# Node features loaded in two parts from another queue and split amid the first codes; extra selects moved one step ahead and their folds one step behind

### What is the reference?

```python
# layer 0: mask = adj != 0
vals = jnp.max(jnp.where(mrows[:, :, None], X[None, :, :], neg), axis=1)
x = _layernorm(x + jnp.where(has_nbr[:, None], vals, 0), axis=-1)
# layer 1
h = x @ W
e = leaky_relu((h @ a_src)[:, None] + (h @ a_dst)[None, :], 0.2)
valid = (adj > 0) & (h.sum(axis=1) != 0)[None, :]
att = where(valid, softmax(where(valid, e, NEG), axis=1), 0)
L = valid.sum(axis=1)
attention = where(att >= THR, att, 0) * L[:, None]   # rows with top <= THR become 0
x = _layernorm(x + elu(h + attention @ h), axis=-1)
```

### What was edited?

In the set-up, the 13 loads of x move from SyncE's queue to ScalarE's, and each is made as two transfers, of partitions 1 to 112 and 113 to 127. The split of x into parts is placed amid the codes of the first two groups on ScalarE, and VectorE makes its third part one group later than the first subtraction. VectorE, not GpSimd, fills row 0 of `x_all`, and the fill of `adj_b` covers one column of each block instead of all. In the loop, `sel_x` has one buffer for each block; the first extra select of a step is made at the end of the step before (in the same group), its gather stays at the end of the step and its fold comes after pair 0 of the next step, where the further rounds follow too; TensorE gathers the further rounds after the pairs of the next step.

```diff
-        sel_x = sb0("sel_x", [P, CHUNK], BF16)
+        sel_x = sb0("sel_x", [P, BLOCKS, CHUNK], BF16)
...
-            for g in range(GROUPS):
-                sp.dma_start(x_all[1:P, g * BLOCKS:(g + 1) * BLOCKS, :],
-                             x[START[g]:START[g] + GCOLS, :].rearrange("(b p) f -> p b f", p=BJ)
-                             ).then_inc(x_loaded[g], 16)
...
-            step(pool.memset(adj_b[:, :, :, :, :], 1.0))
+            step(pool.memset(adj_b[:, :, :, :, 0:1], 1.0))
...
             step(pool.memset(big[:, :], BIG))
             pool.memset(half[:, :], BIG / 2).then_inc(const_ready, 1)
-            pool.memset(x_all[0:1, :, :], FAR).then_inc(row_clear, 1)
...
+            for g in range(GROUPS):
+                rows = x[START[g]:START[g] + GCOLS, :].rearrange("(b p) f -> p b f", p=BJ)
+                for a, b in ((1, 113), (113, P)):
+                    act.dma_start(x_all[a:b, g * BLOCKS:(g + 1) * BLOCKS, :], rows[a - 1:b - 1, :, :]
+                                  ).then_inc(x_loaded[g], 16)
             act.wait_ge(const_ready, 1)
...
+            act.wait_ge(row_clear, 1)
+
+            def high_part(g):
+                blocks = slice(g * BLOCKS, (g + 1) * BLOCKS)
+                act.wait_ge(x_loaded[g], 32)
+                act.activation(parts[:, 0, blocks, :], x_all[:, blocks, :], ACT.Copy).then_inc(hi_ready, 1)
+
+            def middle_part(g):
+                blocks = slice(g * BLOCKS, (g + 1) * BLOCKS)
+                act.wait_ge(rest_ready, g + 1)
+                act.activation(parts[:, 1, blocks, :], x_all[:, blocks, :], ACT.Copy).then_inc(mid_ready, 1)
+
+            split = 0
             for g in range(2):
                 for t in range(TILES):
                     convert(g, g, t)
                 for q in range(BLOCKS):
                     take_transposed(g * BLOCKS + q, g * BLOCKS + q)
+                    high_part(split)
                     take_code(g * BLOCKS + q, g, q)
+                    if split > 0:
+                        middle_part(split - 1)
+                    split += 1
             for t in range(TILES):
                 convert(2, 2, t)
+            for g in range(split, GROUPS):
+                high_part(g)
+                middle_part(g - 1)
+            middle_part(GROUPS - 1)
             sum_excess(0)
             make_fields(0)
             pack_fields(0, three_apart[0])
-            for g in range(GROUPS):
-                blocks = slice(g * BLOCKS, (g + 1) * BLOCKS)
-                act.wait_ge(x_loaded[g], 16)
-                act.wait_ge(row_clear, 1)
-                act.activation(parts[:, 0, blocks, :], x_all[:, blocks, :], ACT.Copy).then_inc(hi_ready, 1)
-                act.wait_ge(rest_ready, g + 1)
-                act.activation(parts[:, 1, blocks, :], x_all[:, blocks, :], ACT.Copy).then_inc(mid_ready, 1)
             act.wait_ge(gone_step, 6)
             act.wait_ge(mid_ready, GROUPS)
             act.activation(parts[0:1, 1, :, :], gone_b[:, 1, :].unsqueeze(1).broadcast_to([1, NBLK, F]), ACT.Copy
...
-            def gather_extra(slot, blk):
-                pe.wait_ge(x_sel, slot + 1)
-                gather(ps_x[:, :], blk, sel_x[:, :]).then_inc(x_gathered, 1)
+            firsts = pe.alloc_register("pe_firsts")
+            laters = pe.alloc_register("pe_laters")
+            for counter in (slots, firsts, laters):
+                pe.reg_mov(counter, 1)
+
+            def gather_first(g, k):
+
+                nth = pe.snap(firsts, min_val=1, max_val=MAX_SLOTS)
+                kept = pe.snap(slots, min_val=1, max_val=MAX_SLOTS)
+                pe.wait_ge(x_first, nth)
+                pe.wait_ge(x_maxed, kept)
+                carry(pe)
+                gather(ps_x[:, :], g * BLOCKS + k, sel_x[:, k, :]).then_inc(x_gathered, 1)
+                pe.reg_add(firsts, firsts, 1)
+                pe.reg_add(slots, slots, 1)
+
+            def gather_more(more, g, k):
+
+                with pe.If(more > 1):
+                    rounds = rounds_of(pe, more)
+                    with pe.Fori(1, rounds):
+                        nth = pe.snap(laters, min_val=1, max_val=MAX_SLOTS)
+                        pe.wait_ge(x_sel, nth)
+                        carry(pe)
+                        gather(ps_x[:, :], g * BLOCKS + k, sel_x[:, k, :]).then_inc(x_gathered, 1)
+                        pe.reg_add(laters, laters, 1)
+                        pe.reg_add(slots, slots, 1)
             for g in range(2):
...
                             for q in (2 * p, 2 * p + 1):
                                 last = gather(ps_g[:, q, :], g * BLOCKS + q, picked[:, q, :])
                             last.then_inc(pair_done[p], 1)
+                        if j > 0:
+                            gather_more(*late)
                         ranks(b + 2 * BLOCKS, ga, k)
                         pe.wait_ge(solo_kept, b + 1)
                         gather(ps_g[:, 4, :], g * BLOCKS + 4, picked[:, 4, :]).then_inc(solo_done, 1)
                         more = more_of(pe, word, k)
                         with pe.If(more > 0):
-                            rounds = rounds_of(pe, more)
-                            base = pe.snap(slots, min_val=0, max_val=MAX_SLOTS)
-                            with pe.Fori(0, rounds) as e:
-                                gather_extra(base + e, g * BLOCKS + k)
-                            pe.reg_add(slots, slots, rounds)
+                            gather_first(g, k)
+                        late = (more, g, k)
+                        if j == CU - 1:
+                            gather_more(*late)
...
+            dve.memset(x_all[0:1, :, :], FAR).then_inc(row_clear, 1)
+            dve.wait_ge(row_clear, 1)
...
-            dve.wait_ge(row_clear, 1)
+
+            def last_part(g):
+                blocks = slice(g * BLOCKS, (g + 1) * BLOCKS)
+                dve.wait_ge(rest_ready, g + 1)
+                dve.wait_ge(mid_ready, g + 1)
+                dve.tensor_tensor(parts[:, 2, blocks, :], x_all[:, blocks, :], parts[:, 1, blocks, :], ALU.subtract
+                                  ).then_inc(last_ready, 1)
             for g in range(GROUPS):
                 blocks = slice(g * BLOCKS, (g + 1) * BLOCKS)
-                dve.wait_ge(x_loaded[g], 16)
+                dve.wait_ge(x_loaded[g], 32)
                 dve.tensor_reduce(low_g[:, g, :], x_all[:, blocks, :].rearrange("p b f -> p f b"), AX_X, ALU.min
                                   ).then_inc(lo_ready, 1)
-                dve.wait_ge(lo_ready, 2 * g + 1)
...
                 dve.wait_ge(hi_ready, g + 1)
                 dve.tensor_tensor(x_all[:, blocks, :], x_all[:, blocks, :], parts[:, 0, blocks, :], ALU.subtract
                                   ).then_inc(rest_ready, 1)
-                dve.wait_ge(mid_ready, g + 1)
-                dve.tensor_tensor(parts[:, 2, blocks, :], x_all[:, blocks, :], parts[:, 1, blocks, :], ALU.subtract
-                                  ).then_inc(lo_ready, 1)
+                if g > 0:
+                    last_part(g - 1)
+            last_part(GROUPS - 1)
             dve.tensor_reduce(low_p[:, :], low_g[:, :, :].rearrange("p g f -> p f g"), AX_X, ALU.min
...
-            def select_extra(slot, q, k):
-                dve.tensor_scalar(sel_x[:, :], code[:, slot, q, :],
-                                  cap_k[:, bass.ds(k + PICKS, 1)], code_k[:, bass.ds(k + PICKS, 1)],
-                                  ALU.min, ALU.is_equal).then_inc(x_sel, 1)
-
-            def keep_extra(slot, b):
-                dve.wait_ge(x_gathered, slot + 1)
+            def select_first(slot, q):
+                dve.tensor_scalar(sel_x[:, q, :], code[:, slot, q, :], cap_k[:, PICKS:PICKS + 1], 128.0 - PICKS,
+                                  ALU.min, ALU.is_equal).then_inc(x_first, 1)
+
+            def keep_extra(nth, b):
+                dve.wait_ge(x_gathered, nth)
                 dve.wait_ge(pair_kept[0], b + 2)
                 dve.tensor_tensor(best[:, 0, :], best[:, 0, :], ps_x[:, :], ALU.max).then_inc(x_maxed, 1)
-                dve.wait_ge(x_maxed, slot + 1)
+                dve.wait_ge(x_maxed, nth + 1)
                 carry(dve)
+
+            def keep_extras(more, slot, q, b):
+                with dve.If(more > 0):
+                    rounds = rounds_of(dve, more)
+                    base = dve.snap(slots, min_val=1, max_val=MAX_SLOTS)
+                    keep_extra(base, b)
+                    with dve.If(rounds > 1):
+                        with dve.Fori(1, rounds) as e:
+                            dve.tensor_scalar(sel_x[:, q, :], code[:, slot, q, :],
+                                              cap_k[:, bass.ds(e + PICKS, 1)], code_k[:, bass.ds(e + PICKS, 1)],
+                                              ALU.min, ALU.is_equal).then_inc(x_sel, 1)
+                            keep_extra(base + e, b)
+                    dve.reg_add(slots, slots, rounds)
...
                     for k in range(PICKS):
```

(47 more changed lines are left out.)

### Where does the old version spend its time?

The page is one execution under the profiler, slowest core; times in us unless marked ns, Lnnn a source line. Parts: engine busy times, 40 slices in busy tenths (PEclk is TensorE's granted clock), DMA queues, the critical chain, the costliest instruction groups (busy, mean ns, idle before and its releaser), DMA issues.

```text
span 7402.0 us, 124139 instructions
## 1 busy us (share of the span) xinstructions
PE 5921.7 (80%) x34583; PEld 3537.8 (48%) x34583; DVE 6151.9 (83%) x7120; ACT 4925.3 (67%) x7980; POOL 19.0 (0%) x35
## 2 busy tenths in 40 slices
PE   0399998998898988998999889886576777777676
PEld 0144443444444443444444444443576666766666
DVE  0598887888888988998888888884898989899897
ACT  0477675766666766776767666662777777777776
POOL 1000000000000000000000000000000000000000
PEclk9999999999999999999999999997788898889898
DMA  0233332333333333332333333321212121212212
GB/s 28 63 97 92 89 92 75 92 92 85 86 88 85 97 86 84 96 99 80 94 89 97 83 86 89 86 78 46 68 60 63 61 62 60 64 61 62 62 60 60
DMA packets 311003, 573.63 MB, mean 77 GB/s; under 512 B 34956, under 2 KB 168800, under 8 KB 310128
## 3 DMA queue, kind: packets, MB, share of 16 engines
q1 hardware_dynamic: 310256, 565.24, 26.7%
HBM read 422.60 MB, written 141.43 MB: 76 GB/s over the span
## 4 chain that ended last, share of the span: by engine, by line
PE 36%; DVE 29%; issue 24%; DVEq 4%; ACT 4%; SPq 3%; DMA 1%; ACTq 0%
PE ps L650 26%; DVE best L846 7%; DVE wts L990 4%; PE ps L765 3%; DVE wts L1025 3%; DVE best L854 3%; SPq L280 2%; DVE sel_all L835 2%; DVE best L864 2%; DVE wts L995 2%; PE ps L757 2%; ACT pen L546 2%; ACT wts L540 2%; PE ps L641 2%; PE ps L632 2%
## 5 line engine op out<-in xcount | busy, mean ns | idle before, releaser
L650 PE MATMUL ps<-sel_all,parts 128*128 128x512 bf16 x15600 | 3826.2, 386 | 189.9 <-DVE best L846 171.0
L846 DVE TENSOR_TENSOR best<-best,ps 128x1024 f32<-128x1024 f32 x2048 | 2477.0, 1216 | 378.2 <-issue 196.0
L650 PEld LDWEIGHTS ps<-sel_all,parts 128*128 128x128 bf16 x15600 | 1478.1, 99 | 1930.8 <-issue 235.7
L435 ACT ACTIVATE code<-ps 128x512 bf16<-128x512 f32 x1050 | 623.9, 594 | 1114.2 <-PE ps L641 1106.7
L757 PE MATMUL ps<-identf,wts 128*128 128x128 f32 x4096 | 593.0, 296 | 676.0 <-DVE wts L1025 674.7
L765 PE MATMUL ps<-hid,wT 128*128 128x128 f32 x8192 | 1059.2, 288 | 1.9 <-ACT wT L560 1.1
L765 PEld LDWEIGHTS ps<-hid,wT 128*128 128x128 f32 x8192 | 1027.3, 205 | 5.9 <-ACT wT L560 5.7
L430 ACT ACTIVATE adj_t<-ps 128x512 bf16<-128x512 bf16 x1050 | 614.6, 585 | 369.6 <-PE ps L632 369.6
L757 PEld LDWEIGHTS ps<-identf,wts 128*128 128x128 f32 x4096 | 504.8, 153 | 717.0 <-DVE wts L1025 610.1
L418 ACT ACTIVATE adj_b<-adj_i 128x635 bf16<-128x635 int32 x844 | 615.2, 729 | 180.7 <-DMA adj_i<-in_adj 170.8
L560 ACT ACTIVATE wT<-ps 128x1024 f32<-128x1024 f32 x512 | 521.3, 1020 | 320.0 <-PE ps L765 283.4
(11 more groups left out here) (133 smaller groups left out, 2860.4 us busy)
## 6 DMA issues: line engine op xcount, KB each, us to landing
adj_i<-in_adj SPq DMA_DIRECT2D x848, 317.5 KB, 3.3
pen_scratch<-pen_o SPq DMA_DIRECT2D x844, 158.8 KB, 3.3
pen<-pen_scratch SPq DMA_DIRECT2D x256, 512.0 KB, 3.8
x_all<-in_x SPq DMA_DIRECT2D x13, 317.5 KB
m_x<-in_x SPq DMA_DIRECT2D x16, 256.0 KB, 2.6
dcol<-d_scratch SPq DMA_DIRECT2D x1, 4096.0 KB, 12.3
out_x<-x_all SPq DMA_DIRECT2D x4, 1024.0 KB, 7.5
counts<-code SPq DMA_DIRECT2D x209, 5.0 KB
```

Of the source, the lines that this page charges most:

```text
L650: last = pe.matmul(dst, parts[:, part, blk, :], picked, start=(part == 0), stop=(part == 2))
L846: dve.tensor_tensor(acc, acc, got, ALU.max).then_inc(pair_kept[p], 1)
```

### How long did it take before?

| what | value |
|---|---|
| time, median of 3 (lowest to highest) | 7399.26 us (7398.52 to 7400.27) |
| the profiled execution's own time | 7404.13 us |
| its span | 7402.0 us, mean granted clock 0.932 |
| busy in the span: PE, DVE, ACT | 80%, 83%, 67% |
| set-up, up to the first select of the loop (0 to about 298 us) | between 100 and 195 us no engine is busy and the mean DMA share is 0.07 |
| layer-0 loop, stretch 350 to 5000 us (4650 us) | PE 4210.77 us, DVE 4015.80 us, ACT 3145.11 us busy; granted clock 0.97 |
| layer 1, stretch 5400 to 5600 us (200 us) | PE 144.61 us, DVE 180.38 us busy; granted clock 0.87 |
| chain of waits that ended last | PE 36%, DVE 29%, issue 24%, DVEq 4%, ACT 4%, SPq 3% |

### What was predicted before the run?

The prediction took SyncE's queue to bound the set-up and TensorE and VectorE to be near full in the loop. It summed 7399 - 203 (set-up) - 110 (loop) = 7086 us, 8 in 10 between 7005 and 7185 us.

### What happened to the run time?

New time over old: 0.9591, so faster.

| what | before | after |
|---|---|---|
| time, median (lowest to highest) | 7398.89 us (7395.31 to 7400.27, 4 runs) | 7096.31 us (7090.82 to 7101.77, 4 runs) |
| span of the profiled execution | 7402.0 us | 7089.1 us |
| first select of the layer-0 loop | 297.97 us | 92.86 us |
| loop, from there to the start of the last write of the maxima | 4670.6 us | 4558.9 us |
| PE, DVE, ACT busy | 80%, 83%, 67% | 82%, 87%, 69% |

The ratio is 0.9591 (95% interval 0.9579 to 0.9603): 302.6 us less by the medians, 312.9 us less by the two profiled spans. Of the 312.9 us the set-up has 205.1 us and the loop 111.7 us; what follows the loop gave back 4 us. The loop's 111.7 us hold some scatter: the old loop took 4670.6 us in the trace of the kernel before and 4663.5 us in the trace of a kernel with only the new set-up.

A forecast was written before the change was run, and what follows sets the result against it.

The forecast's parts named there:

- The set-up's sum: Set-up before the layer-0 loop: 170 + 29 + 9 - 5 = 203 us saved.
- 170 us for the wait: Set-up: ScalarE's 170.3 us idle behind the twelve loads of x in SyncE's queue goes.
- 29 us for the split put amid the codes: Set-up: ten of 13 groups' split go amid the codes, three stay bare; about 29 of 46.7 us saved.
- 9 us for the counts beside it: Set-up: the 9 us of counts between codes and split now run beside the split.
- 5 us taken off because ScalarE first issues the transfers: Set-up: issuing 26 transfers ahead of its work starts ScalarE about 5 us later.
- The loop's term: Layer-0 loop: only waits can be won, about 0.3 of 373.6 us, so 110 us saved.
- The factor 0.3: Loop: share expected to be won of TensorE's 177.6 us select waits plus VectorE's 196.0 us issue gaps.
- The first: Loop: further rounds stay serial, but TensorE has the next pairs behind it; no size of its own within the 110 us.
- The second reason: Loop: register work meets running instructions more often, against VectorE's 196.0 us of issue gaps; no separate size.
- The forecast that in the loop only waits can be won: Loop: TensorE and VectorE are both near full, so only their waits, 177.6 and 196.0 us, can shrink.
- The way named for slower: Loop: added branch in 1040 steps shows as 1.26 us in one of four, 328 us, ending at 7524 us; slower: 0.02.

### Why was the prediction right, and where a step of it missed?

The change took 302.6 us off 7398.89 us, and its main cause is the load of x in the set-up. Made whole, on 127 partitions, each of its 13 transfers took about 15 us (twelve held SyncE's queue for 180.5 us), and ScalarE waited 170.3 us for the adjacency behind them. Made as 112 and 15 partitions in the same queue, with nothing else changed, 26 transfers were issued in 17.25 us and the kernel took 7231.33 us, 166.6 us less. Moved whole to ScalarE's queue, they held that engine until 183.6 us instead, and the kernel took 7390.0 us, no gain. So it is the shape of the transfer that brings the gain. An order that lets the adjacency of group 1 go ahead of the whole loads was not tried. By these traces it could not have reached as far: whole loads hold a queue for about 183 us, and 15.75 us of work need all of x before the loop can start, about 199 us together by this estimate, where the two transfers alone let it start at 127.44 us. The mean DMA share of 0.07 while these loads ran is about one of 16 engines, and that agrees with the Trainium skill, "DMA: Bandwidth & Descriptors", section "Why a DMA increments its semaphore by 16 and not by 1": a transfer uses as many DMA engines, up to 16, as divide its outer sizes evenly, one for 127 partitions.

The set-up's sum was 203 us: 170 us for the wait, 29 us for the split put amid the codes, 9 us for the counts beside it, and 5 us taken off because ScalarE first issues the transfers. With the whole new set-up and the old loop the kernel took 7191.21 us, 206.7 us less; by the traces the loop starts 205.1 us sooner. The terms were near too. ScalarE's wait of 170.3 us for the adjacency went. The split after the codes shrank by 37.9 us, from 46.7 to 8.8 us, and cost 4.8 us back amid the codes (the codes of a group took 14.3 us on ScalarE instead of 11.9 us, twice). The 9.0 us between the codes and the split went. ScalarE's first `pen_o` came 7.3 us later (23.53 against 16.19 us) instead of 5. Together that is 170.3 + 37.9 - 4.8 + 9.0 - 7.3 = 205.1 us.

The loop's term was 110 us, 0.3 of the two sums of 177.6 us (TensorE waiting for an extra select) and 196.0 us (issue gaps of VectorE). Its size held: 94.9 us between the timed kernels with the old and the new loop, 111.7 us between the traces of before and after. The factor 0.3 was a guess without a working, so that the size came out near is in part luck. Two reasons stood behind it, and they did not count alike.

The first was that in the further rounds of a step, those after its first extra round, TensorE has the next pairs behind it. This is what the traces bear out. Of 104.2 us that the new loop saved against the old one, both with the new set-up, 59.1 us lie in the 49 stretches with further rounds, 1.2 us in each; a stretch goes from one solo fold, the last regular fold of a step, to the next. In the old loop VectorE waited 80.6 us there for TensorE to finish the next pair, which it began only after the last round; in the new loop the pairs are done before, and the wait is 13.7 us. The rounds stay one chain of select, gather and fold, and TensorE still waits 123.9 us for their selects.

The second reason, that the register work meets running instructions more often, is the step that missed: it was given the same 0.3 and brought little. In the trace before, 196.0 us of issue gaps stood ahead of VectorE's folds of a pair, 1.26 us each; after, 13.2 us are left, and gaps of 0.68 us stand behind the late folds (99.3 us ahead of a select, 22.7 us ahead of a fold). But the 203 stretches with a single extra round became only 19.1 us shorter, 0.09 us each, and of that up to 0.06 us can be the cheaper select (0.35 instead of 0.41 us). What the gaps gave was taken by other waits: in these stretches VectorE waits 51.9 us for TensorE in the new loop and 33.0 us in the old one. The last 26.0 us lie in the 771 stretches without an extra round, 0.03 us each, for which no run shows a cause.

With the further rounds left out of both loops, the old and the new one were still 93.0 us apart. That does not show that these rounds gave nothing: the edit that leaves them out puts more register work into the old loop's gap (1.26 instead of 1.16 us in the middle), and the 203 stretches with one round, whose work it does not change, took 23.5 us more in the old loop and 8.6 us less in the new. No run changed the further rounds or the gap alone, so the shares are read from the traces and not shown by a timed pair.

The forecast that in the loop only waits can be won also left something out. TensorE's busy time for the same 21763 matmuls fell by 77.7 us, from 4234.8 to 4157.1 us, and its granted clock over the loop rose from 0.97 to 0.98, where 1.00 stands for 2.4 GHz and the lower level is 1.2 GHz. With the further rounds left out both loops have 0.99. How much of the gain came by the clock no run separates. The new place also keeps a wait: in four steps between 800 and 850 us TensorE waited 1.02 to 1.09 us for pair 1's PSUM to come free, behind a fold and a select; over the whole loop its waits for folds of pairs are 178.4 us against 171.0 us before.

The select made a step ahead gave nothing: put back to the start of its own step, the kernel took 7096.55 us against 7096.31 us. TensorE's waits for a select belonged to the further rounds, which the change does not select ahead: with these left out, the old loop had 10.0 us of such waits instead of 174.9 us.

The way named for slower, the added branch showing in each fourth step for 328 us, did not come: 254 steps of 1040 have extra rounds, and the middle stretch without one took 3.68 us after and 3.66 us before.

### What carries over to other kernels?

Look at the DMA share while a load runs: the 0.07 here was near 1/16, as one engine of 16 would give. Cutting 127 partitions into 112, a multiple of 16, and 15 brought 166.6 us, where a move of the whole loads to another queue brought none that could be measured. Such a move only moves the wait when the other engine has work of its own behind the issue.

Where a chain goes back and forth between two engines, give the one that will be needed next its work before the chain starts. Here that is TensorE's next pairs ahead of the further rounds, and it saved 1.2 us in each of 49 stretches. Do not count a gap on a full engine as won when it shrinks: look at the length of the whole step.

When a run leaves work out by an edit of a count or a condition, look whether the edit lies in the gap that is measured. Here it made the old loop slower in steps whose work was not changed, and the pair's 93.0 us seemed to say the opposite of what the traces say.

### What did the runs show of the hardware that was not expected?

Issuing the loads holds the issuing engine until most of them are through: 182.68 us of ScalarE's time for 13 whole loads, 20.68 us for the 26 transfers of the same bytes. It holds a small transfer behind them too: the issue of W (64 KB) took 14.73 us behind the whole loads in SyncE's queue and 0.43 us with the loads in the other queue.

In steps with one extra round, VectorE was idle 1.16 us (the middle value) between the fold of that round, whose completion it awaits ahead of a run-time branch, and the next step's first fold; the fold itself is 0.68 us long. A count expression longer by an addition and a shift made it 1.26 us. With only the end of that branch and a select behind the fold it was 0.66 us.
